# A two-layer graph network on one core: earlier reloaded products, a shorter prologue, and the last turn's product taken from its stage

## Chip, cores and metric

One NeuronCore of a Trainium2 chip, one program. The metric is the device time of one execution in microseconds; before the change the median of three runs is 2247.96 (2247.07 to 2251.43). An execution is called by its engines: TensorE (PE), VectorE (DVE), ScalarE (ACT), GpSimd (POOL) and SyncE (SP, which here only starts transfers).

## What is computed

The reference, cut to what matters (N = 6250 nodes of 96 features, E = 200000 edges sorted by dst, 17 edge attributes):

```python
h = jnp.maximum(_layernorm(x), 0.0)
w = jax.nn.relu(edge_attr @ W1.T + b1) @ W2.T + b2      # per edge
agg = jax.ops.segment_sum(w * h[src], dst)              # layer 0
x = x + jax.nn.relu(h @ Ws.T + bs + agg @ Wn.T + bn)
h = jnp.maximum(_layernorm(x), 0.0)
out = jax.ops.segment_sum(h[src] @ W + b, dst)          # layer 1
x = x + out / jnp.clip(deg, 1.0, None)[:, None]
```

## The kernel before

Nodes lie in 49 tiles of 128, in 7 blocks of 7 tiles (`BLOCKS`, `Q`). Edges are processed from the highest dst down, in 196 groups of 1024 (`GROUPS`).

**Prologue.** VectorE centres each block of x (`center`, L1180 to L1184), GpSimd squares it (L720), VectorE sums the squares (`normal_stage`, L1190, L1192), ScalarE takes the root and, tile by tile, scale and relu (`normal_of`, L802), SP stores the block in `node_table` (L517). GpSimd also clears the two accumulators, one part behind each square (`clear_part`, L715). In turn 5 VectorE computes the third part of the first weights and of the edges (L1226, L1205); SP stores these before table blocks 5 and 6. When all seven blocks have landed, GpSimd starts to gather.

**Layer 0, one group at a time.** GpSimd gathers the 1024 source rows by 8 indirect transfers (`gather`, L736) into one of 4 buffers; group g may begin when the product of group g-4 is done (`msg_done`). TensorE: hidden layer (L970), edge weights (L979), then `aggregate` (L1001), a matmul of messages with a one-hot matrix. VectorE multiplies weights and gathered rows (L1491), builds the one-hot (L1262) and adds the sums to `acc[0]` (L1433).

**Layer 1 through counts.** Layer 1 doesn't gather. For every "turn" (34 of them, `TURNS`; a turn covers some groups) TensorE counts how often each source node goes to each of 256 columns of dst nodes (`count`, L992), ScalarE copies the counts to one of two stages (L848), and `keep` writes them to DRAM (`counts_dram`, L855). A turn's counts are 49 tiles of 128 x 256. The sum of a turn is counts times the new features (`parts1_rows`), tile by tile: `apply`, L1014, one matmul of 291 columns per tile and chunk, two chunks (`CHUNKS`). VectorE folds each chunk (L1391), TensorE merges them (L1037), VectorE adds them to `acc[1]` (L1408).

Since edges run from high dst to low, the sums of a block of nodes are final before the loop ends: block 6 after group 16, block 1 after group 124 (`FINAL`); the update of a block (12 VectorE and 4 ScalarE steps) is spread over 9 groups, and its features are there at `READY` = 26, 41, 60, 80, 106, 132 for blocks 6 to 1. Block 0 is updated after the last group.

So a product of turn t with tiles lo to hi can be taken once the turn has closed and the blocks of those tiles are ready. Three kinds exist, in tables that are computed at the top of the file:
- straight from the stage when the turn closes, with the tiles ready by then (30 `EVENTS` without `again`);
- reloaded: counts come back from DRAM into one of two `halves` of 21 tiles, which lie in `acc[0]` over columns of final nodes (`load_again`, L562). 19 of them (`AGAIN`) from slot 134 on, `READY[1] + 1` being the earliest, since both halves need nearly all of `acc[0]`;
- after the last group: 37 items of `LATE`, loaded through a ring of 8 buffers (`load_counts`, L552; `late_apply`).

An event has a slot: TensorE takes one chunk behind `aggregate` of group slot, the other behind that of slot + 1, and the merge in slot + 2. SP issues a reload when it comes to group slot + 2; it runs ahead, held only by `first_ids` (L575, L585), which waits for the product of the group 4 back. The order on every engine is that of the Python loops. Turn 33 closes at group 193 and its 42 tiles are taken in slots 194 and 195.

## Time and profile before

| | |
|---|---|
| runs, median | 2247.96 us |
| profiled execution, its own time | 2243.05 us |
| span of the profile | 2241.2 us |
| TensorE busy, mean granted clock | 1917.7 us (86%), 0.906 |
| VectorE, ScalarE busy | 1634.8 us (73%), 932.4 us (42%) |
| GpSimd busy | 1528.8 us (68%) |

Times in the views are microseconds from the start of the span; the granted clock is a share of 2.4 GHz. A row of the timeline gives start, length, engine, line, operation, operands and count; in brackets stands how long the engine was idle before it and what released it. "Issue" means that it waited for nothing that the profile shows.

### The profile page before, as it was taken

How to read it: one execution, taken by the hardware profiler on the slowest of the kernel's cores; microseconds unless marked ns; L12 is line 12 of the kernel's file. 1: busy time of each engine (PE TensorE's matmuls, PEld its weight loads, DVE VectorE, ACT ScalarE, POOL GpSimd, SP SyncE). 2: the span in 40 equal slices, each digit the busy share in tenths (PEclk: the TensorE clock that was granted, in tenths of full speed). 3: DMA queues.
4: the chain of work that ended last, by engine and by line, in shares of the span. 5: the costliest groups of instructions: out<-in, count | busy, mean ns of one | idle time of the engine just before them, and what ended most of it. 6: DMA issues, size and time to landing. Idle time of an engine off the chain costs nothing.

```text
span 2241.2 us, 44092 instructions
## 1 busy us (share of the span) xinstructions
PE 1917.7 (86%) x13883; PEld 1432.3 (64%) x13884; DVE 1634.8 (73%) x5009; ACT 932.4 (42%) x1611; POOL 1528.8 (68%) x1605
## 2 busy tenths in 40 slices
PE   0877989899899989888898888999998998768997
PEld 0765555566666666666666666776776777656776
DVE  7878878787787777776776668777677888764445
ACT  3213656666565555554455334333333343330001
POOL 5777777777777777777777777777777777772000
PEclk9966999999899999999989888999999999888997
DMA  5433655535444343343433433444444444334651
GB/s 142 125 92 74 199 181 175 183 114 157 119 113 145 110 137 101 88 116 89 107 83 81 105 80 101 130 121 136 115 121 129 122 127 122 104 112 145 244 183 44
DMA packets 175746, 278.55 MB, mean 124 GB/s; under 512 B 89063, under 2 KB 129303, under 8 KB 168266
## 3 DMA queue, kind: packets, MB, share of 16 engines
q1 hardware_dynamic: 120620, 140.18, 19.9%
q0 software_dynamic: 50016, 76.92, 16.4%
q10 hardware_dynamic: 4896, 58.72, 6.8%
q8 instruction: 118, 1.93, 0.4%
q14 instruction: 96, 0.79, 0.1%
HBM read 185.63 MB, written 90.04 MB: 123 GB/s over the span
## 4 chain that ended last, share of the span: by engine, by line
POOL 59%; issue 21%; PE 11%; DVE 5%; DMA 2%; POOLq 1%; DVEq 0%; ACT 0%; SPq 0%
POOL gat L736 58%; PE apply_ps L1014 2%; PE count_ps L1014 2%; DMA gat<-node_table,idx 2%; PE hid_ps L1014 2%; PE w_ps L979 1%; PE count_ps L992 1%; PE agg_ps L1037 1%; PE agg_ps L1001 1%; DMA idx<-src_ids 1%; PE count_ps L1161 1%; DVE stat L1192 1%; DVE h_all L1420 1%; DVE hot L1391 1%; DVE arena L1491 1%
## 5 line engine op out<-in xcount | busy, mean ns | idle before, releaser
L736 POOL DMA_INDIRECT gat<-node_table,idx x1563 | 1502.4, 961 | 487.3 <-issue 485.5
L848 ACT ACTIVATE stage_words<-count_ps 128x490 f32 (+6 forms) x1208 | 658.1, 545 | 886.2 <-PE count_ps L992 768.9
L979 PE MATMUL w_ps<-w2t_sb,arena 97*128 97x96 f32 x3136 | 487.2, 308 | 225.4 <-DVE arena L1491 223.4
L1420 DVE TENSOR_SCALAR h_all<-iota,num_now 128x490 f16<-128x490 f16 (+6 forms) x1568 | 621.6, 396 | 69.8 <-PE count_ps L992 62.5
L979 PEld LDWEIGHTS w_ps<-w2t_sb,arena 97*128 97x128 f32 x3136 | 461.5, 222 | 284.8 <-DVE arena L1491 262.9
L992 PE MATMUL count_ps<-h_all 128*128 128x490 f16 (+6 forms) x2416 | 576.7, 346 | 22.0 <-ACT stage_words L848 15.2
L1422 DVE TENSOR_SCALAR h_all<-iota,num_now 128x256 f16<-128x256 f16 (+1 forms) x1568 | 448.0, 286 | 0.0
L1491 DVE TENSOR_TENSOR arena<-w_ps,gat 128x768 f32<-128x768 f32 x196 | 186.9, 954 | 253.6 <-DMA gat<-node_table,idx 253.3
L992 PEld LDWEIGHTS count_ps<-h_all 128*128 128x128 f16 x2416 | 225.4, 108 | 216.9 <-issue 110.6
L1001 PEld LDWEIGHTS agg_ps<-hot,arena 128*96 128x96 f32 x3136 | 318.4, 177 | 22.7 <-issue 9.8
L1001 PE MATMUL agg_ps<-hot,arena 128*96 128x96 f32 x3136 | 323.2, 260 | 0.0
L783 ACT ACTIVATE arena<-hid_ps 96x1024 f32<-96x1024 f32 x196 | 199.3, 1017 | 107.6 <-PE hid_ps L970 103.7
L970 PE MATMUL hid_ps<-arena 54*96 54x512 bf16 x1176 | 192.5, 439 | 53.4 <-DMA arena<-edge_parts 53.4
L1014 PE MATMUL apply_ps<-parts_rows,stage_words 128*128 128x291 bf16 x1659 | 219.8, 288 | 0.0
L1014 PEld LDWEIGHTS apply_ps<-parts_rows,stage_words 128*128 128x128 f16 x1659 | 161.5, 97 | 52.5 <-issue 0.4
L1262 DVE TENSOR_TENSOR hot<-w_ps,rel 128x768 f32<-128x768 f32 x196 | 185.9, 949 | 6.9 <-PE w_ps L979 6.6
L970 PEld LDWEIGHTS hid_ps<-arena 54*96 54x96 bf16 x1176 | 62.4, 131 | 144.4 <-issue 129.4
L1391 DVE TENSOR_REDUCE merge_rows<-apply_ps 128x97 f32<-128x291 f32 x98 | 44.8, 457 | 99.2 <-PE apply_ps L1014 99.0
L1014 PE MATMUL apply_ps<-parts_rows,acc 128*128 128x291 bf16 x861 | 114.5, 287 | 0.0
L1014 PEld LDWEIGHTS apply_ps<-parts_rows,acc 128*128 128x128 f16 x861 | 83.4, 97 | 25.8
L1408 DVE TENSOR_TENSOR acc<-acc,agg_ps 97x128 f32 (+1 forms) x172 | 57.9, 337 | 37.6 <-issue 19.7
L932 ACT ACTIVATE stage_words<-acc 97x896 f32<-97x896 f32 x7 | 6.5, 947 | 164.8 <-DVEq L1654 154.0
(163 smaller groups left out, 1013.0 us busy)
## 6 DMA issues: line engine op xcount, KB each, us to landing
acc<-counts_dram SPq DMA_DIRECT2D x22, 1344.0 KB, 7.7
gat<-node_table,idx POOLq DMA_INDIRECT x1563
edge_parts<-arena SPq DMA_DIRECT2D x196, 108.0 KB
arena<-edge_parts SPq DMA_DIRECT2D x392, 54.0 KB
arena<-edge_flat SPq DMA_DIRECT2D x49, 288.0 KB
counts_dram<-stage_words ACTq DMA_DIRECT2D x5, 2688.0 KB
counts_dram<-stage_words ACTq DMA_DIRECT2D x4, 3136.0 KB
stage_words<-counts_dram SPq DMA_DIRECT2D x9, 1344.0 KB, 6.7
```

The costliest lines, as they stand in the source:

```text
L736: pool.indirect_dma_start(gat[s][:, j, :], None, table[0], bass.IndirectOffsetOnAxis(ap=idx[s][:, j:j + 1], axis=0)).then_inc(gat_in[s], 16)
L783: nc.scalar.activation(hid[0:D, :], hid_ps[0:D, :], ACT.Relu).then_inc(relu_done, 1)
L848: nc.scalar.activation(stages[t % 2][:, :, bass.ds(at_column + part * x.nodes, x.nodes)], count_ps[fill % BANKS][:, 0:x.keys].rearrange("p ...
L970: last = nc.tensor.matmul(hid_ps[0:D, half * HALF:(half + 1) * HALF], w1_rows[rows, k, :], ea[s][rows, :], start=(k == 0), stop=(k == K3 - 1))
L979: last = nc.tensor.matmul(w_ps[:, j, 0:D], hid[:, j * P:(j + 1) * P], w2t_sb[:, :], start=True, stop=True)
L992: last = nc.tensor.matmul(count_ps[fill % BANKS][:, 0:x.keys].rearrange("p (q r) -> p q r", q=Q), low_hot(v, tile, part * P, (part + 1) * ...
L1001: last = nc.tensor.matmul(agg_ps[0:D, 0:W], msg[g % 2][:, j, :], hot32[g % 2][:, j, :], start=(j == 0), stop=(j == J - 1))
L1014: last = nc.tensor.matmul(bank, counts[:, tile - lo, m * P:(m + 1) * P], parts1_rows[:, tile, 0:R * D1], start=(tile == lo), stop=(tile == ...
L1262: nc.vector.tensor_tensor(to, iota_ps.unsqueeze(1).to_broadcast(shape), rel[:, g, :].unsqueeze(2).unsqueeze(3).to_broadcast(shape), ALU.is ...
L1420: nc.vector.tensor_scalar(key_hot(v, tile, x), iota16[:, 0:x.keys].rearrange("p (q r) -> p q r", q=Q), now[:, 0, j:j + 1], None, ALU.is_equal)
L1422: last = nc.vector.tensor_scalar(low_hot(v, tile, 0, x.parts * P), iota16[:, 0:x.parts * P], now[:, 1, j:j + 1], None, ALU.is_equal)
L1491: nc.vector.tensor_tensor(msg[g % 2], w_ps[:, :, 0:D], gat[s], ALU.mult).then_inc(msg_done, 1)
```

## The change

- **Reloads.** The lower addresses of final nodes are freed last, so the upper half (`halves[1]`, over blocks 4 to 6) is used as soon as block 4 is ready, from slot 62 on, and the lower one after `READY[1]` as before. A loop picks at each free slot the closed turn with the most tiles outside, up to 21 and at least 14, and keeps slots clear in which a block's products go to the same bank. This gives 32 reloaded products in place of 19: 14 in slots 62 to 131, 18 in slots 134 to 180.
- **Last turn.** Turn 33 has no event any more. Its 42 tiles are the first item of `LATE` (`STAGED`), read from the stage after block 0's products. The second stage's two ring buffers are free only behind it.
- **`LATE`** has 35 items: the staged one, 9 of 14 tiles and 25 of 7. Before it had 13 of 21, 8 of 14 and 16 of 7. Loads are one fewer than items.
- **Prologue.** GpSimd clears 3200 columns of `acc[1]` at the start and nothing between its squares; VectorE clears the rest (6464 and 3360 columns) behind the group bounds and the update's buffer `xb` later. The last block's relu is one VectorE instruction. The third parts of weights and edges, and their transfers, follow the seven table stores. SP sends the bounds one group earlier.

```diff
@@ -59,3 +59,2 @@
 MID = 4
-AGAIN = 19
@@ -140,20 +139,40 @@
 HALF_TILES = 21
-LEFT = [(t, TILES - EARLY[t] - n * HALF_TILES) for n in range(2) for t in range(TURNS) if TILES - EARLY[t] - (n + 1) * HALF_TILES >= Q]
-EVENTS = [Event(t, TILES - EARLY[t], TILES, CLOSE[t] + 1) for t in range(TURNS) if EARLY[t]]
+CLEARED = 3200
+STAGED = (TURNS - 1, TILES - EARLY[-1], TILES)
+EVENTS = [Event(t, TILES - EARLY[t], TILES, CLOSE[t] + 1) for t in range(TURNS - 1) if EARLY[t]]
 TAKEN = {e.slot + m for e in EVENTS for m in range(CHUNKS)}
-AT = READY[1] + 1
-for n in range(AGAIN):
-    while AT in TAKEN or AT + 1 in TAKEN:
+OPEN = {1: READY[4], 0: READY[1]}
+OUTSIDE = [TILES - EARLY[t] for t in range(TURNS)]
+LOADS = [0, 0]
+USED = [-S, -S]
+AT = READY[4] + 1
+while AT < GROUPS - 7:
+    clash = {AT, AT + 1} & TAKEN or any(u in (AT + 1, AT + 2) for u in UPDATE.values())
+    now = [u for u in OPEN if AT > OPEN[u] and AT >= USED[u] + S]
+    lowest = Q * min(k for k in READY if READY[k] < AT)
+    closed = [t for t in range(TURNS - 1) if CLOSE[t] + S <= AT]
+    sizes = [min(HALF_TILES, OUTSIDE[t] - lowest) for t in closed]
+    if clash or not now or max(sizes) < 2 * Q:
         AT += 1
-    t, hi = LEFT[n]
-    EVENTS.append(Event(t, hi - HALF_TILES, hi, AT, n))
+        continue
+    t = sizes.index(max(sizes))
+    u = min(now, key=lambda u: USED[u])
+    EVENTS.append(Event(t, OUTSIDE[t] - sizes[t], OUTSIDE[t], AT, (u, LOADS[u])))
+    OUTSIDE[t] -= sizes[t]
+    LOADS[u] += 1
+    USED[u] = AT
     AT += CHUNKS
 EVENTS.sort(key=lambda e: e.slot)
-AGAINS = [e for e in EVENTS if e.again is not None]
+AGAINS = [[e for e in EVENTS if e.again is not None and e.again[0] == u] for u in range(2)]
 JOBS = CHUNKS * len(EVENTS)
 REST = [min(e.lo for e in EVENTS if e.turn == t) if any(e.turn == t for e in EVENTS) else TILES for t in range(TURNS)]
-LATE = []
-for t, hi in LEFT[AGAIN:]:
-    LATE.append((t, hi - HALF_TILES, hi))
-    REST[t] = hi - HALF_TILES
+REST[-1] = STAGED[1]
+LATE = [STAGED]
+for t in range(TURNS - 1):
+    while REST[t] > HALF_TILES:
+        LATE.append((t, REST[t] - HALF_TILES, REST[t]))
+        REST[t] -= HALF_TILES
 LATE += [(t, 0, REST[t]) for t in range(TURNS)]
@@ -511,7 +531,2 @@
                 sp.wait_ge(normal_done, it + 1)
-                if it == 5:
-                    sp.wait_ge(w1_ready, 1)
-                    sp.dma_start(w1_parts, w1_split[:, :, :]).then_inc(w1_out, 16)
-                    store_edges(0)
-                    load_edges(1)
                 sp.dma_start(nodes(table[0][it * Q * P:(it + 1) * Q * P, :]), h_sb[:, it * Q:(it + 1) * Q, 0:D]).then_inc(table_out, 16)
@@ -523,2 +538,6 @@
+            sp.wait_ge(w1_ready, 1)
+            sp.dma_start(w1_parts, w1_split[:, :, :]).then_inc(w1_out, 16)
+            store_edges(0)
+            load_edges(1)
             sp.wait_ge(w1_out, 16)
@@ -530,2 +549,3 @@
                     sp.wait_ge(root_out, 16 * BLOCKS)
+                    sp.wait_ge(xb_zeroed, 1)
                 if n > 0:
@@ -549,3 +569,3 @@
-                t, lo, hi = LATE[r]
+                t, lo, hi = LATE[r + 1]
                 sp.wait_ge(counts_out[t % 2], 16 * (t // 2 + 1))
@@ -556,9 +576,10 @@
-                if e.again > 1:
-                    sp.wait_ge(applied, CHUNKS * (EVENTS.index(AGAINS[e.again - 2]) + 1))
+                u, n = e.again
+                if n > 0:
+                    sp.wait_ge(applied, CHUNKS * (EVENTS.index(AGAINS[u][n - 1]) + 1))
                 else:
-                    sp.wait_ge(dve_up, (BLOCKS - 2) * DVE_STEPS + 2)
+                    sp.wait_ge(dve_up, ORDER.index(4 if u else 1) * DVE_STEPS + 2)
                 sp.wait_ge(counts_out[e.turn % 2], 16 * (e.turn // 2 + 1))
-                sp.dma_start(halves[e.again % 2].rearrange("p t n -> p (t n)"),
-                             counts_dram[e.turn, :, e.lo * CW:e.hi * CW]).then_inc(again_in[e.again % 2], 16)
+                sp.dma_start(halves[u][:, 0:e.hi - e.lo, :].rearrange("p t n -> p (t n)"),
+                             counts_dram[e.turn, :, e.lo * CW:e.hi * CW]).then_inc(again_in[u], 16)
@@ -567,3 +588,3 @@
                 sp.wait_ge(counts_out[u], 16 * (TURNS // 2))
-                sp.wait_ge(applied, early_jobs(TURNS - 2 + u))
+                sp.wait_ge(applied, early_jobs(TURNS - 2) if u == 0 else JOBS + CHUNKS)
@@ -614,4 +635,4 @@
                     for r in range(4):
-                        if r == 2:
-                            sp.wait_ge(applied, CHUNKS * (EVENTS.index(AGAINS[-1]) + 1))
+                        if r >= 2:
+                            sp.wait_ge(applied, CHUNKS * (EVENTS.index(AGAINS[r - 2][-1]) + 1))
                         load_counts(r)
@@ -620,3 +641,3 @@
                 first_ids(g)
-                if g == 1:
+                if g == 0:
                     bounds()
@@ -640,2 +661,3 @@
                 load_counts(r)
+            store_block(BLOCKS - 1, ORDER[-1])
             stage_done_with(1)
@@ -643,5 +665,4 @@
                 load_counts(r)
-            store_block(BLOCKS - 1, ORDER[-1])
-            for r in range(RING, len(LATE)):
-                sp.wait_ge(applied, JOBS + CHUNKS * (r - RING + 1))
+            for r in range(RING, len(LATE) - 1):
+                sp.wait_ge(applied, JOBS + CHUNKS * (r - RING + 2))
                 load_counts(r)
@@ -702,2 +723,4 @@
                                pattern=[[-1, P]], channel_multiplier=1).then_inc(pool_consts, 1)
+            pool.memset(gat[0], 0.0).then_inc(acc_ready, 1)
+            pool.memset(acc_rows[1][:, 0:CLEARED], 0.0).then_inc(acc_ready, 1)
             pool.iota(iota16[:, :], [[1, HALF]], base=0, channel_multiplier=0,
@@ -707,11 +730,2 @@
-            pool.memset(gat[0], 0.0).then_inc(acc_ready, 1)
-            pool.memset(xb[:, :, :], 0.0).then_inc(acc_ready, 1)
-            def clear_part(n):
-                rows, part = acc_rows[n % 2], (W + NPAD + W) // 4
-                width = rows.shape[1]
-                pool.memset(rows[:, n // 2 * part:width if n // 2 == 3 else (n // 2 + 1) * part], 0.0).then_inc(acc_ready, 1)
             for it in range(BLOCKS):
@@ -720,3 +734,2 @@
                 pool.tensor_tensor(xc[:, it * Q:(it + 1) * Q, :], rows, rows, ALU.mult).then_inc(squared, 1)
-                clear_part(it)
                 if it == 2:
@@ -726,3 +739,2 @@
                     pool.tensor_tensor(edge_rows, edge_rows, edge_split[:, 0, :], ALU.subtract).then_inc(edge_rest, 1)
-            clear_part(BLOCKS)
             for x in SECTIONS:
@@ -730,3 +742,3 @@
                           allow_small_or_imprecise_dtypes=True).then_inc(unit_consts, 1)
-            pool.wait_ge(acc_ready, 10)
+            pool.wait_ge(acc_ready, 2)
             pool.wait_ge(table_out, 16 * BLOCKS)
@@ -814,4 +826,2 @@
                     edge_second(0)
-            normal_of(BLOCKS - 1)
             def transpose_of(it, m):
@@ -1023,4 +1033,5 @@
                 else:
-                    pe.wait_ge(again_in[e.again % 2], 16 * (e.again // 2 + 1))
-                    counts = halves[e.again % 2]
+                    u, load = e.again
+                    pe.wait_ge(again_in[u], 16 * (load + 1))
+                    counts = halves[u]
                 pe.wait_ge(dve_up, parts_wait(e.lo))
@@ -1084,4 +1095,4 @@
                 job = JOBS + CHUNKS * r + m
-                if m == 0:
-                    pe.wait_ge(counts_in[r % RING], 16 * (r // RING + 1))
+                if r > 0 and m == 0:
+                    pe.wait_ge(counts_in[(r - 1) % RING], 16 * ((r - 1) // RING + 1))
                 if lo == 0:
@@ -1092,3 +1103,4 @@
                     pe.wait_ge(count_copied, FILL0[GROUPS])
-                apply(job, banks[(2 * r + m) % len(banks)], ring[r % RING], (lo, hi), m)
+                counts = ring[(r - 1) % RING] if r > 0 else stages[t % 2][:, lo:hi, :]
+                apply(job, banks[(2 * r + m) % len(banks)], counts, (lo, hi), m)
@@ -1223,6 +1235,2 @@
                     normal_end(turn - 2)
-                if turn == 5:
-                    dve.wait_ge(w1_step, 3)
-                    nc.vector.tensor_tensor(w1_split[:, 2, :], w1b_sb, w1_split[:, 1, :], ALU.subtract).then_inc(w1_ready, 1)
-                    edge_third(0)
             normal_stage(BLOCKS - 1)
@@ -1230,2 +1238,10 @@
             normal_end(BLOCKS - 1)
+            dve.wait_ge(dve_norm, BLOCKS)
+            dve.wait_ge(normal_done, BLOCKS - 1)
+            h = h_sb[:, (BLOCKS - 1) * Q:TILES, 0:D]
+            nc.vector.scalar_tensor_tensor(h, h, 0.0, stat[:, 3, (BLOCKS - 1) * Q:TILES].unsqueeze(2).to_broadcast([P, Q, D]),
+                                           ALU.max, ALU.mult).then_inc(normal_done, 1)
+            dve.wait_ge(w1_step, 3)
+            nc.vector.tensor_tensor(w1_split[:, 2, :], w1b_sb, w1_split[:, 1, :], ALU.subtract).then_inc(w1_ready, 1)
+            edge_third(0)
@@ -1242,2 +1258,4 @@
             dve.wait_ge(bounds_ready, 1)
+            nc.vector.memset(acc_rows[0], 0.0).then_inc(acc_ready, 1)
+            nc.vector.memset(acc_rows[1][:, CLEARED:FRONT + NPAD + CW], 0.0).then_inc(acc_ready, 1)
             dve.wait_ge(weights_in, 128)
@@ -1382,2 +1400,3 @@
                 nc.vector.memset(stage_words[1], 0.0).then_inc(stages_zeroed, 1)
+                nc.vector.memset(xb[:, :, :], 0.0).then_inc(xb_zeroed, 1)
                 step(nc.vector.memset(parts1_rows[:, :, R * D1:PW], 0.0))
@@ -1477,3 +1496,3 @@
             edge_third(1)
-            dve.wait_ge(acc_ready, 10)
+            dve.wait_ge(acc_ready, 4)
             for g in range(GROUPS + 1):
```

SP in the prologue. Before:

```order
L517 DMA node_table<-h_all 128x7x96 x5
L514 DMA w_parts<-merge_rows 18x288
L504 DMA edge_parts<-arena 32x3x576 x4
L508 DMA arena<-edge_flat 128x576
L517 DMA node_table<-h_all 128x7x96 x2
L521 DMA arena<-w_parts 54x1x288 x2
L585 DMA arena<-edge_parts 54x512 x4
L589 DMA bounds_dram<-bnd 98x3x2
```

And now:

```order
L532 DMA node_table<-h_all 128x7x96 x7
L540 DMA w_parts<-merge_rows 18x288
L524 DMA edge_parts<-arena 32x3x576 x4
L528 DMA arena<-edge_flat 128x576
L536 DMA arena<-w_parts 54x1x288 x2
L606 DMA arena<-edge_parts 54x512 x2
L610 DMA bounds_dram<-bnd 98x3x2
```

The seven table stores now stand ahead of the weights' and the edges' transfers, and the bounds follow the edge rows of one group instead of two.

TensorE, group 62 and the start of 63 (`apply_ps` is written by `apply`; `stage_words` is a stage, `acc` a reloaded half). Before:

```order
L992 MATMUL count_ps<-h_all 128x392 x4
L1037 MATMUL agg_ps<-merge_rows 97x128
L1037 MATMUL agg_ps<-merge_rows 97x224
L1001 MATMUL agg_ps<-hot_0,arena 96x96 x8
L992 MATMUL count_ps<-h_all 128x392 x4
L979 MATMUL w_ps<-w2t_sb,arena 128x96 x4
L992 MATMUL count_ps<-h_all 128x392 x4
L979 MATMUL w_ps<-w2t_sb,arena 128x96 x4
L992 MATMUL count_ps<-h_all 128x392 x4
L970 MATMUL hid_ps<-arena 96x512 x6
```

And now:

```order
L1002 MATMUL count_ps<-h_all 128x392 x4
L1048 MATMUL agg_ps<-merge_rows 97x128
L1048 MATMUL agg_ps<-merge_rows 97x224
L1011 MATMUL agg_ps<-hot_0,arena 96x96 x8
L1002 MATMUL count_ps<-h_all 128x392 x4
L1024 MATMUL apply_ps<-parts_rows,acc 128x291 x21
L989 MATMUL w_ps<-w2t_sb,arena 128x96 x4
L1002 MATMUL count_ps<-h_all 128x392 x4
L989 MATMUL w_ps<-w2t_sb,arena 128x96 x4
L1002 MATMUL count_ps<-h_all 128x392 x4
```

Behind the last count matmuls of group 62 a chunk of 21 matmuls on a reloaded half is added; group 63 has the other.

TensorE at the end. Before:

```order
L979 MATMUL w_ps<-w2t_sb,arena 128x96 x8
L1001 MATMUL agg_ps<-hot_0,arena 96x96 x8
L1014 MATMUL apply_ps<-parts_rows,stage_words 128x291 x42
L1001 MATMUL agg_ps<-hot_1,arena 96x96 x8
L1014 MATMUL apply_ps<-parts_rows,stage_words 128x291 x42
L1008 MATMUL w_ps<-wnt_sb,acc 128x96 x7
L1037 MATMUL agg_ps<-merge_rows 97x128
L1037 MATMUL agg_ps<-merge_rows 97x224
L1014 MATMUL apply_ps<-parts_rows,stage_words 128x291 x21
L1014 MATMUL hid_ps<-parts_rows,stage_words 128x291 x42
L1037 MATMUL agg_ps<-hot_0 97x128
```

And now:

```order
L989 MATMUL w_ps<-w2t_sb,arena 128x96 x8
L1011 MATMUL agg_ps<-hot_0,arena 96x96 x8
L1011 MATMUL agg_ps<-hot_1,arena 96x96 x8
L1018 MATMUL w_ps<-wnt_sb,acc 128x96 x7
L1024 MATMUL apply_ps<-parts_rows,stage_words 128x291 x42
L1024 MATMUL hid_ps<-parts_rows,stage_words 128x291 x56
L1048 MATMUL agg_ps<-hot_0 97x128
L1048 MATMUL agg_ps<-hot_0 97x224
L1024 MATMUL count_ps<-parts_rows,stage_words 128x291 x21
L1048 MATMUL agg_ps<-hot_1 97x128
L1048 MATMUL agg_ps<-hot_1 97x224
```

The 42 matmuls on the stage move from ahead of the last aggregation and behind it to behind block 0's products; of the 56 in one row 42 are the staged product's second chunk and 14 the first chunk of the next item, (turn 0, tiles 0 to 14).

## Rows read from the trace of the kernel before

**Rows 1.** The page: the chain that ended last, and the costliest group.
```profile
POOL 59%; issue 21%; PE 11%; DVE 5%; DMA 2%; POOLq 1%; DVEq 0%; ACT 0%; SPq 0%
...
L736 POOL DMA_INDIRECT gat<-node_table,idx x1563 | 1502.4, 961 | 487.3 <-issue 485.5
```

**Rows 2.** Timeline of GpSimd: the first and the last gather.
```profile
53.17 1.12 POOL L736 DMA_INDIRECT gat<-node_table,idx  x1 [11.19 <-issue]
...
2030.70 0.94 POOL L736 DMA_INDIRECT gat<-node_table,idx  x1 [0.30 <-issue]
```

**Rows 3.** Waits of VectorE, 690 to 1330: total, times, longest.
```profile
DVE arena L1491 <- DMA gat<-node_table,idx: 106.0, 53, 4.6
```

**Rows 4.** Timeline: product of group 0, first gather of 4; the same of 14, 18.
```profile
66.13 0.95 DVE L1491 TENSOR_TENSOR arena<-w_ps,gat 128x768 f32<-128x768 f32 x1
...
88.08 0.94 POOL L736 DMA_INDIRECT gat<-node_table,idx  x1 [0.31 <-issue]
...
212.93 0.94 DVE L1491 TENSOR_TENSOR arena<-w_ps,gat 128x768 f32<-128x768 f32 x1
...
233.15 0.95 POOL L736 DMA_INDIRECT gat<-node_table,idx  x1 [0.30 <-issue]
```

**Rows 5.** Timeline of the prologue.
```profile
33.91 0.85 DVE L1180 TENSOR_REDUCE stat<-stage_words 128x7 f32<-128x672 f32 x1
...
36.65 3.46 DVE L1192 TENSOR_SCALAR stat<-stat 128x7 f32<-128x7 f32 x1
37.18 2.90 POOL L715 MEMSET acc<- 128x1616 f32 x2
...
42.21 3.81 ACT L802 ACTIVATE h_all<-h_all,stat 128x96 f32<-128x96 f32 x14
...
46.85 1.05 SPq L517 DMA_DIRECT2D node_table<-h_all  x2
...
60.48 0.26 DVE L1249 CAST merge_rows<-hot 128x196 f32<-128x196 int32 x1 [10.88 <-DMA hot<-bounds_dram]
```

**Rows 6.** Timeline: a clear on VectorE and a gather beside it.
```profile
200.85 5.29 DVE L1382 MEMSET stage_words<- 128x6272 f32 x1 [1.26 <-issue]
...
201.91 0.94 POOL L736 DMA_INDIRECT gat<-node_table,idx  x1 [0.30 <-issue]
```

**Rows 7.** Windows: length, busy (x) of PE, PEld, DVE, ACT, POOL, granted clock, DMA share, GB/s.
```profile
803.14:813.36 10.22, 10.06 (x83) 7.64 (x83) 7.75 (x25) 5.12 (x9) 7.78 (x9) 1.00 0.23 51
...
700.00:900.00 200.00, 181.31 (x1326) 128.82 (x1324) 150.59 (x456) 113.49 (x193) 152.06 (x158) 0.94 0.42 119
1500.00:1700.00 200.00, 187.89 (x1508) 146.96 (x1507) 148.71 (x488) 67.33 (x113) 151.53 (x160) 0.96 0.44 123
```

**Rows 8.** Timeline of TensorE behind the last gather; two merges of each size of item.
```profile
2042.56 1.70 PE L1008 MATMUL w_ps<-wnt_sb,acc 96*128 96x96 f32 x14
...
2057.97 4.92 PE L1014 MATMUL count_ps<-parts_rows,stage_words 128*128 128x291 bf16 x21
...
2088.04 0.76 PE L1037 MATMUL agg_ps<-hot 128*97 128x128 f32 x4
...
2093.89 0.76 PE L1037 MATMUL agg_ps<-hot 128*97 128x128 f32 x4
...
2110.57 0.76 PE L1037 MATMUL agg_ps<-hot 128*97 128x128 f32 x4
...
2114.66 0.76 PE L1037 MATMUL agg_ps<-hot 128*97 128x128 f32 x4
...
2203.16 0.81 PE L1037 MATMUL agg_ps<-hot 128*97 128x128 f32 x4 [0.32 <-DVE hot L1391]
...
2206.05 0.81 PE L1037 MATMUL agg_ps<-hot 128*97 128x128 f32 x4 [1.21 <-DVE hot L1391]
```

**Rows 9.** Timeline of VectorE: the last product; the last step of block 0's update.
```profile
2033.18 0.96 DVE L1491 TENSOR_TENSOR arena<-w_ps,gat 128x768 f32<-128x768 f32 x1 [4.73 <-DMA gat<-node_table,idx]
...
2058.24 0.86 DVE L1473 TENSOR_TENSOR parts_rows<-rb,parts_rows 128x672 bf16<-128x672 f32 x1 [0.84 <-ACT parts_rows L872]
```

9 lines of the change are left out of this document (5 added, 4 removed).

## Prediction

> **What bounds the kernel now.** I read the chain of waits and the groups first. GpSimd holds 59% of the chain, nearly all of it in one line, the gather L736, which runs 1563 times with a mean of 961 ns and sits idle only on its own issue [rows 1]. A gather of 0.94 us and an issue gap of 0.30 make 1.25, so eight of them set a pace of 10.0 to 10.1 us for each of the 196 groups. The first starts at 53.17 and the last at 2030.70 [rows 2]: 53 us of prologue, a stream of 1978.5 us, and 209.6 us from its end (2031.64) to the end of the span. In the stream the others wait for GpSimd and not the other way: from 690 to 1330 us VectorE's product L1491 waited 53 times, 106.0 us in all, for gathered rows [rows 3]. So three lengths add up, and I cost each edit in the length that it touches.
>
> How far may the others fall behind before GpSimd waits? It may gather group g once the product of group g-4 is done. The tightest case is group 18: its first gather is at 233.15, and the product of group 14 ended at 213.87 [rows 4]. That leaves 19.3 us. Later it is more.
>
> **Prologue.** The chain is VectorE's centring, GpSimd's square, ScalarE's root and relu, SP's table stores, then the gather. While GpSimd clears an accumulator, VectorE's smallest instruction is held: a 128x7 TENSOR_SCALAR from 36.65 lasts 3.46 us and ends with two memsets of together 2.90 [rows 5], so one memset is 1.45. The terms:
> - Clears off GpSimd: six turns with one memset each. VectorE's own work and the square that stays in front fill part of it; I take 1.2 us a turn, 7 us, and 2.9 for the last pair: 10.
> - The rest of the first weights and of the edges leaves turn 5. VectorE's 128x7 op of turn 4 ends near 30.4, the next reduction starts at 33.91 [rows 5]: 3.5.
> - Seven of the last 14 relus (3.81 us in all) go to one VectorE instruction; the block product of the same shape there takes 0.86 (the tail's step in [rows 9]): 1.9 minus 0.86, but ScalarE's last roots then end sooner too. I take 1.5.
> - SP: the last relus end at 46.02, but both table stores go out between 46.85 and 47.90 [rows 5], behind edge transfers. In the new order all seven stores stand together (first place of the order): 1.4.
> - Landing: the first gather comes 5.3 us after the last store. Without edge traffic in front it may be between nothing and 2.3 us less; I take 0.6.
>
> Together 17 us, bounds 14 and 20. The first gather should start near 36.
>
> What is late next? The first product needs the weight rows, the group bounds and now two clears on VectorE of 6464 and 3360 columns. A clear of 6272 takes 5.29 [rows 6], so these take 8.3 us. They stand where VectorE waited 10.88 us for the bounds, until 60.48 [rows 5], so they are half covered: I expect the first product near 55 to 57 instead of 66.13. It then lags the gathers by some 8 us more. At group 4 the slack was 88.08 - 67.08 = 21.0 us [rows 4] and falls to 13: covered. If nothing drained up to group 18, 11 us would be left there.
>
> The Trainium skill, SBUF — State Buffer, SBUF: two separate sides, speaks against this move: VectorE in a two-port mode and GpSimd exclude each other for a whole instruction, and a gather's descriptors can't be written meanwhile. The trace doesn't agree for a memset on VectorE: beside the one at 200.85 a gather keeps 0.94 us [rows 6]. [...]
>
> **The stream.** Fourteen reloaded products (28 runs of 21 or 14 matmuls) now lie in slots 62 to 131, where none was (second place of the order). Two merges of 21-tile items are 5.85 us apart [rows 8]: 42 matmuls at 0.125 and 0.6 of merge. Fourteen events have 287 tiles, so 72 us of matmuls and 8 of merges: 80 us of TensorE against the 106 us in which the group loop waited for gathers [rows 3]. In detail: a group with a 21-tile chunk takes TensorE 10.22 us, 10.06 of it busy, at a granted clock of 1.00 [rows 7], so without the chunk 7.6. Slots 60 to 79 need 20 x 7.6 + 189 tiles x 0.25 + 9 x 0.6 + 1.7 for block products = 206 us against 202 of gathers: 4 us late. Slots 80 to 99, with count matmuls of 343 and 294 columns instead of 392, break even, and from 100 on it recovers. With a starting lag of 6 us the peak is some 15, inside the slack. Slots 132 to 182 get lighter: 308 reloaded tiles instead of 399. From 700 to 900 us TensorE is 181.31 busy at a clock of 0.94; from 1500 to 1700, where reloads are densest, 187.89 at 0.96, and GpSimd keeps its pace in both [rows 7].
>
> On SP a reload waits for the last product out of the same half, 4 groups earlier, and the next group's ids and edges are queued behind it. SP runs some five groups ahead and the wait costs it about one; the kernel before does the same from slot 134 on. On VectorE each event adds some 2.5 us: 35 us over 700 in which it is 75% busy [rows 7]. Stream: 0, bounds -2 and +20.
>
> **After the last gather.** Before, TensorE applies 42 tiles between the last two aggregations and again after them, and block 0's products follow at 2042.56 [rows 8]. Now the aggregation follows at once on the last product of L1491 (2033.18 to 2034.14 [rows 9]). TensorE comes from idling and its clock may be low, so I give the aggregation 3 us and the block products 3.3, twice the 1.70 of the row: they end near 2041 instead of 2044.3. The update of block 0 takes 15 us as before (its last step ends at 2059.1 [rows 9]). The staged product, 10.5 us, runs beside it and hides, but the next item now begins at tile 0 and waits for the update: near 2055.5, where its counterpart began at 2057.97 [rows 8]. That is 2.5 us.
>
> From there cost goes by item. Merges are 5.85 us apart for 21 tiles, 4.10 for 14 and 2.88 for 7 [rows 8]; the last is VectorE's pace, since 14 matmuls and a merge are 2.35. Before: 12 x 5.85 + 8 x 4.10 + 16 x 2.88 = 149.1, and the trace has 148.9 (2057.97 to 2206.86). After: 9 x 4.10 + 25 x 2.88 = 108.9. That is 40 us less; at TensorE's price alone the 196 tiles would give 49, so 9 are lost to short items. The end (34 us) stays. Together 42.5 us, bounds 38 and 47.
>
> **Sum.** 17 + 0 + 42.5 = 59.5 us less. The profiled execution took 2243.05, so 2183.5; the median of the runs is 4.91 higher, so about **2188 us**. No change means within 0.2%, about what a measurement of this kernel can tell.
>
> **Rivals.**
> - TensorE becomes the bound in slots 62 to 131. If a loaded group needs 0.7 us more than I reckon, 40 of them add 28 us, some 12 past the slack. For it: the group in [rows 7] leaves TensorE 0.16 us idle. Against: the 106 us of waiting. 2188 + 12 = 2200.
> - The clears on VectorE hold up the gathers after all: 2188 + 8 = 2196. [...]
> - The prologue gives little, because the square alone still holds VectorE or the stores land no sooner. Gain 5 instead of 17: 2200.
> - Slower: under the denser load TensorE's clock is granted at its lower level (1.2 GHz). A 21-tile chunk then costs 4.92 [rows 8] instead of 2.63 and a loaded group 17 to 20 us instead of 10.2. Each such group loses at least 7, so with 20 us of slack and 60 of gain it decides from about twelve more such groups on: 2250 to 2300. Against: the densest stretch has the highest clock [rows 7].
> - The change isn't what its few words say: the table holds 32 reloaded products before the end, not 48. The sum goes by the table, so this moves nothing in it.
>
> **Chances.** Forecast 0.66 (its own range 2180 to 2196), TensorE bound 0.18, clears 0.07, prologue 0.05, slower clock 0.04. The range 2177 to 2205 holds the forecast with its bounds, the second and third rival and most of the first. Faster 0.95, same 0.01, slower 0.04.
>
> **What would show it.** First gather at 34 to 39. Gathers still idle only on issue, and a stream 1978 us long. VectorE's wait for gathers from 690 to 1330 down from 106 to about 30. TensorE from 700 to 900 above 190 busy at 0.95 or more. After the last gather some 167 us, with TensorE idle for 3 to 5 us between the staged product and the next item, then merges 4.1 and 2.9 apart. It is wrong if GpSimd waits for products between groups 62 and 131, or if the tail's items keep another pace.

## The result and the profile after

The changed kernel takes 2194.63 us (median, 2193.15 to 2201.97) against 2247.52 beside it: a ratio of 0.977, 95% interval 0.974 to 0.979. Forecast were 2188 and a range of 2177 to 2205. The profiled execution took 2195.85 us; its span is 2194.0, its mean granted clock 0.920.

By stages (first gather; from there to the end of the last gather; from there to the end of the span):

| | first gather | stream | behind it |
|---|---|---|---|
| before [rows 2] | 53.17 | 1978.5 | 209.6 |
| after | 37.55 | 1983.95 | 172.5 |
| forecast | 36 | 1978.5 | 167.1 |

The page of the changed kernel: the chain and the costliest group, as in [rows 1].

```profile
POOL 56%; issue 21%; PE 10%; DVE 7%; DMA 3%; ACT 1%; POOLq 1%; DVEq 1%; SPq 0%; ACTq 0%
...
L748 POOL DMA_INDIRECT gat<-node_table,idx x1563 | 1508.0, 965 | 483.9 <-issue 480.8
```

GpSimd sets the pace as before, and it still idles on issue alone. But its 1563 gathers are busy for 1508.0 us instead of 1502.4: they got 4 ns longer on average, 5.6 us in all, and that is the 5.5 us by which the stream got longer.

The timeline of the prologue and of the first product, to be held against [rows 4, 5]; a row gives start, length, engine, line, operation, operands, count.

```profile
15.80 17.37 SPq L532 DMA_DIRECT2D node_table<-h_all  x7
...
17.66 1.31 POOL L734 TENSOR_TENSOR stage_words<-h_all 128x672 f32<-128x672 f32 x1
17.77 1.92 DVE L1196 TENSOR_TENSOR h_all<-stage_words,stat 128x672 f32<-128x672 f32 x1
...
31.93 0.86 DVE L1242 SCALAR_TENSOR_TENSOR h_all<-h_all,stat 128x672 f32<-128x672 f32 x1 [1.73 <-ACT h_all L814]
...
37.55 1.12 POOL L748 DMA_INDIRECT gat<-node_table,idx  x1 [7.93 <-issue]
...
40.58 5.45 DVE L1259 MEMSET acc<- 128x6464 f32 x1 [1.41 <-issue]
...
41.46 0.95 POOL L748 DMA_INDIRECT gat<-node_table,idx  x1 [0.30 <-issue]
...
57.52 0.95 DVE L1510 TENSOR_TENSOR arena<-w_ps,gat 128x768 f32<-128x768 f32 x1
```

The last table store goes out at 33.2 and the first gather starts 4.4 us later (5.3 before). A gather beside the clear keeps 0.95 us. The first product comes at 57.52, just past the 55 to 57 forecast.

Waits of VectorE from 690 to 1330, and windows (columns as in [rows 7]):

```profile
DVE arena L1510 <- DMA gat<-node_table,idx: 67.6, 32, 5.5
...
DVE merge_rows L1410 <- PE apply_ps L1024: 65.7, 41, 3.6
```

```profile
700.00:900.00 200.00, 190.28 (x1453) 139.30 (x1452) 151.28 (x460) 108.68 (x185) 151.64 (x159) 0.97 0.48 146
...
1500.00:1700.00 200.00, 176.41 (x1386) 137.57 (x1385) 146.12 (x479) 64.78 (x108) 151.54 (x160) 0.94 0.42 118
```

The wait for gathers fell from 106.0 to 67.6, not to 30. TensorE's clock from 700 to 900 rose from 0.94 to 0.97 and GpSimd's pace stayed (151.64 busy, 152.06 before).

Windows of the edge-weight products alone (tile `w_ps`; busy time of PE, PEld and DVE, then clock and DMA), before and now:

```profile
690.00:1330.00 640.00, 154.35 (x1008) 145.85 (x1008) 120.72 (x128) 0.91 0.39 102
...
690.00:1330.00 640.00, 140.58 (x1016) 134.83 (x1016) 118.44 (x126) 0.96 0.44 128
```

Nearly the same work takes 13.8 us less at the higher clock.

Timeline behind the last gather; [rows 8, 9] are the counterpart. First the last aggregation as it was before, then the changed kernel:

```profile
2035.95 1.52 PE L1001 MATMUL agg_ps<-hot,arena 128*96 128x96 f32 x16
```

```profile
2020.56 0.94 POOL L748 DMA_INDIRECT gat<-node_table,idx  x1 [0.30 <-issue]
2023.11 0.96 DVE L1510 TENSOR_TENSOR arena<-w_ps,gat 128x768 f32<-128x768 f32 x1 [5.49 <-DMA gat<-node_table,idx]
...
2024.28 2.88 PE L1011 MATMUL agg_ps<-hot,arena 128*96 128x96 f32 x16 [6.29 <-DVE acc L1452]
...
2027.69 3.30 PE L1018 MATMUL w_ps<-wnt_sb,acc 96*128 96x96 f32 x14 [0.53 <-DVE acc L1452]
...
2030.79 7.80 PE L1024 MATMUL apply_ps<-parts_rows,stage_words 128*128 128x291 bf16 x42
...
2038.43 5.42 PE L1024 MATMUL hid_ps<-parts_rows,stage_words 128*128 128x291 bf16 x42
...
2040.12 0.76 ACT L878 ACTIVATE parts_rows<-xb 128x672 bf16<-128x672 f32 x1 [1.87 <-DVE xb L1483]
2043.88 0.46 DVE L1410 TENSOR_REDUCE hot<-hid_ps 128x97 f32<-128x291 f32 x1 [3.79 <-PE hid_ps L1024]
...
2044.90 0.85 DVE L1488 TENSOR_TENSOR rb<-xb,parts_rows 128x672 f32<-128x672 f32 x1
...
2047.56 3.56 PE L1024 MATMUL hid_ps<-parts_rows,stage_words 128*128 128x291 bf16 x14 [3.71 <-issue]
...
2057.88 0.81 PE L1048 MATMUL agg_ps<-hot 128*97 128x128 f32 x4 [0.33 <-DVE hot L1410]
...
2060.76 0.81 PE L1048 MATMUL agg_ps<-hot 128*97 128x128 f32 x4 [0.32 <-DVE hot L1410]
...
2082.90 0.76 PE L1048 MATMUL agg_ps<-hot 128*97 128x128 f32 x4
...
2087.00 0.76 PE L1048 MATMUL agg_ps<-hot 128*97 128x128 f32 x4
```

Two things to see. After 6.29 us of idling TensorE takes 2.88 for the last aggregation (1.52 before), 3.30 for the block products (1.70) and 7.80 for the staged product's first chunk (5.42 at full clock). The granted clock is 0.50, the 1.2 GHz level, from 2024.28 to 2031 and 0.68 on average in that chunk. After 3.71 us of idling it is 0.50 again, and the next item's first chunk takes 3.56 (14 matmuls take 1.92 at full clock). And the update's step L1488 could start at 2040.9, when ScalarE is done, but starts at 2044.90: VectorE has the fold of the staged product's second chunk in front of it. TensorE idles 3.71 in front of the next item, and from there on the items keep 4.10 and 2.88: both as reckoned.

### The profile page after: what moved, and what is told of

Same layout as the page of the kernel before. It is cut to its first block, busy times and chain, and to the rows that moved or that the text cites. A ratio compares the mean times of both kernels' runs of the same rounds, so it can differ in the third digit from the quotient of the medians.

```text
span 2194.0 us, 44371 instructions
## 1 busy us (share of the span) xinstructions
PE 1894.7 (86%) x13923; PEld 1418.8 (65%) x13924; DVE 1653.8 (75%) x5083; ACT 931.7 (42%) x1604; POOL 1525.4 (70%) x1597
## 4 chain that ended last, share of the span: by engine, by line
POOL 56%; issue 21%; PE 10%; DVE 7%; DMA 3%; ACT 1%; POOLq 1%; DVEq 1%; SPq 0%; ACTq 0%
POOL gat L748 56%; PE apply_ps L1024 2%; PE count_ps L1002 2%; DMA gat<-node_table,idx 2%; PE w_ps L989 1%; PE agg_ps L1011 1%; PE hid_ps L1024 1%; DVE h_all L1439 1%; DVE hot L1410 1%; DVE acc L1427 1%; PE hid_ps L980 1%; PE count_ps L1024 1%; DMA arena<-edge_flat 1%; PE count_ps L1173 1%; ACT stage_words L858 1%
## 5 line engine op out<-in xcount | busy, mean ns | idle before, releaser
L748 POOL DMA_INDIRECT gat<-node_table,idx x1563 | 1508.0, 965 | 483.9 <-issue 480.8
L989 PE MATMUL w_ps<-w2t_sb,arena 97*128 97x96 f32 x3136 | 470.4, 300 | 196.3 <-DVE arena L1510 194.8
L989 PEld LDWEIGHTS w_ps<-w2t_sb,arena 97*128 97x128 f32 x3136 | 447.2, 216 | 248.5 <-DVE arena L1510 226.6
L1002 PE MATMUL count_ps<-h_all 128*128 128x490 f16 (+6 forms) x2416 | 567.2, 342 | 20.9 <-ACT stage_words L858 13.5
L1441 DVE TENSOR_SCALAR h_all<-iota,num_now 128x256 f16<-128x256 f16 (+1 forms) x1568 | 447.9, 286 | 0.0
L1510 DVE TENSOR_TENSOR arena<-w_ps,gat 128x768 f32<-128x768 f32 x196 | 186.7, 952 | 233.9 <-DMA gat<-node_table,idx 233.6
L795 ACT ACTIVATE arena<-hid_ps 96x1024 f32<-96x1024 f32 x196 | 199.3, 1017 | 113.6 <-PE hid_ps L980 108.1
L1024 PE MATMUL apply_ps<-parts_rows,stage_words 128*128 128x291 bf16 x1561 | 208.3, 289 | 0.0
L1280 DVE TENSOR_TENSOR hot<-w_ps,rel 128x768 f32<-128x768 f32 x196 | 185.8, 948 | 7.4 <-PE w_ps L989 7.1
L1024 PEld LDWEIGHTS apply_ps<-parts_rows,stage_words 128*128 128x128 f16 x1561 | 152.5, 98 | 50.2
L1024 PE MATMUL apply_ps<-parts_rows,acc 128*128 128x291 bf16 x1225 | 164.2, 287 | 0.0
L1024 PEld LDWEIGHTS apply_ps<-parts_rows,acc 128*128 128x128 f16 x1225 | 118.8, 97 | 38.0
L1410 DVE TENSOR_REDUCE merge_rows<-apply_ps 128x97 f32<-128x291 f32 x122 | 55.8, 457 | 108.5 <-PE apply_ps L1024 105.7
L1427 DVE TENSOR_TENSOR acc<-acc,agg_ps 97x128 f32 x192 | 64.6, 337 | 46.1 <-issue 21.8
```

Of the source, the lines that this page charges most:

```text
L748: pool.indirect_dma_start(gat[s][:, j, :], None, table[0], bass.IndirectOffsetOnAxis(ap=idx[s][:, j:j + 1], axis=0)).then_inc(gat_in[s], 16)
L795: nc.scalar.activation(hid[0:D, :], hid_ps[0:D, :], ACT.Relu).then_inc(relu_done, 1)
L989: last = nc.tensor.matmul(w_ps[:, j, 0:D], hid[:, j * P:(j + 1) * P], w2t_sb[:, :], start=True, stop=True)
L1002: last = nc.tensor.matmul(count_ps[fill % BANKS][:, 0:x.keys].rearrange("p (q r) -> p q r", q=Q), low_hot(v, tile, part * P, (part + 1) * ...
L1024: last = nc.tensor.matmul(bank, counts[:, tile - lo, m * P:(m + 1) * P], parts1_rows[:, tile, 0:R * D1], start=(tile == lo), stop=(tile == ...
L1280: nc.vector.tensor_tensor(to, iota_ps.unsqueeze(1).to_broadcast(shape), rel[:, g, :].unsqueeze(2).unsqueeze(3).to_broadcast(shape), ALU.is ...
```

## Experiments

Times are medians; the kernel before took 2246.4 to 2250.5 beside them. The changed kernel is called "the change" here. Since one execution's stream varies (last experiment), I read effects of a few microseconds from the stage that an edit touches.

### Undoing one part

**The old prologue in the change.**

```diff
+                clear_part(it)
...
+                if it == 5:
+                    sp.wait_ge(w1_ready, 1)
...
-            nc.vector.memset(acc_rows[0], 0.0).then_inc(acc_ready, 1)
```

> The changed kernel with the whole prologue of the kernel before. Theory (three lengths that add up): the first gather is back at 53.2 us instead of 37.55, the stream from the first to the last gather and the stretch behind it stay as they are in the changed kernel (1984 and 172.5 us), so 2194.6 + 15.6 = 2210 us. If the clears on VectorE also lengthened gathers beside them (groups 0 to 13 took 147.7 us instead of 146.2), the stream gets up to 1.5 us shorter and the time is 2208.5. Rival (the prologue gives little, because the first product and not the first gather counts): under 2200.

2210.79 us (ratio 0.983, 0.981 to 0.985). First gather at 52.84, stream 1981.6, 170.3 behind. The prologue is worth its own length, 15 to 16 us, as the theory had it; the rival is out.

**Only the clears back on GpSimd** (`clear_part` behind each square; stores, third parts and last relu as changed).

> The changed kernel, only the clears of the accumulators and of the update's buffer are back on GpSimd, one part behind each square; stores, third parts and the last relu stay as changed. By the terms of the prediction the clears are worth 10 us, the rest 7, and together they measured 15.6: first gather at 46 to 48 us, time 2203 to 2205. Rival 1: the clears are worth nearly all, since the square alone held VectorE little: first gather at 51 or later, 2208 or more. Rival 2: the order of the stores is worth most: first gather at 42 or earlier, under 2200.

2203.63 us (0.980, 0.978 to 0.981), first gather:

```profile
45.42 1.12 POOL L754 DMA_INDIRECT gat<-node_table,idx  x1 [7.91 <-issue]
```

So the clears are worth 45.42 - 37.55 = 7.9 us and the rest 53.17 - 45.42 = 7.7. Neither rival holds, and the first gather comes 0.6 us ahead of what was expected; the forecast had 10 and 7.

**Turn 33's product back in slots 194 and 195.** (Both folds of the first tail item stand behind block 0's update here, and not between its steps.)

```diff
-STAGED = (TURNS - 1, TILES - EARLY[-1], TILES)
-EVENTS = [Event(t, TILES - EARLY[t], TILES, CLOSE[t] + 1) for t in range(TURNS - 1) if EARLY[t]]
+EVENTS = [Event(t, TILES - EARLY[t], TILES, CLOSE[t] + 1) for t in range(TURNS) if EARLY[t]]
```

> The changed kernel, but turn 33's product is an event in slots 194 and 195 again and no item of the tail; the folds of the first tail item stand behind the update. Theory of the prediction: the block products end 3 us later against the last gather, so the first tail item starts later, and TensorE has idled for over 10 us before it: 1 to 4 us slower than the changed kernel, 2196 to 2199. Rival (in the changed kernel TensorE idles 6.3 us before the last aggregation and pays for it with a low clock in the aggregation, the block products and the staged product, and VectorE's fold of that product stands ahead of the update's last steps): this version is as fast or faster, 2191 to 2195, with the last aggregation at 1.5 us instead of 2.9.

2195.50 us (0.976, 0.974 to 0.978), and 170.7 behind the last gather: the same as the change within 0.2%. Both stories were half right. The aggregation is back at 1.52 us, but the block products end 12.8 us after the last gather instead of 9.5. Then block 0's update takes 12.3 us with no fold between its steps, where the executions with the change's tail need 15.1 to 16.5. The next item starts 25.1 us after the last gather, in the change 24.6 to 26.1. What staging wins ahead of the update, it loses inside it.

**The reloads alone** (the old prologue, and turn 33's product in the loop with the folds behind the update, as in the run above).

> The kernel before with only the new table of reloaded products (the old prologue, and turn 33's product in slots 194 and 195). If the parts add up, it is the changed kernel plus 15.6 us of prologue plus what the last turn's product is worth (1 to 4): 2211 to 2214, 34 to 37 us faster than the kernel before. Rival (the parts help each other: the shorter prologue is only worth its length when TensorE has room, or the tail's items keep another pace without the staged product): outside 2208 to 2217.

2211.61 us (0.983, 0.982 to 0.985), 170.2 behind the last gather against 209.6. The parts add up. The table of reloads carries the 39 us of the tail. Some of that may be the moved folds: with them out of the way block 0's update takes 12.2 us instead of 14.8, and the next item waits for it.

### What the tail lost

**The fold behind the update.**

```diff
-            fold(JOBS + 1, 1, banks[1])
             select_nodes(len(EVENTS), LATE[0][0], 1)
             rests(n, k)
             thirds(n, k)
+            fold(JOBS + 1, 1, banks[1])
```

> The changed kernel; on VectorE only the fold of the staged product's second chunk moves behind the last two steps of block 0's update. Without folds between its steps that update took 12.3 us (kernel with the last turn's product in the loop: block products end 12.8 us after the last gather, next item begins at 25.1), in the changed kernel 15.3 to 16.5, because the fold waits for a product that ends 20.9 us or more after the last gather. Theory (the fold in front holds the update): the next item begins 21.5 us after the last gather instead of 24.6 to 26.1, TensorE idles under 1 us in front of it and keeps its clock: 3 to 4 us faster than the changed kernel, about 2191. Rival (the update is bound by its own chain over VectorE, ScalarE and the store of x): no change, 2194 to 2196.

2191.65 us (0.974, 0.973 to 0.976); 165.9 behind the last gather. Timeline:

```profile
2042.70 0.76 ACT L878 ACTIVATE parts_rows<-xb 128x672 bf16<-128x672 f32 x1 [1.78 <-DVE xb L1483]
...
2043.49 0.86 DVE L1488 TENSOR_TENSOR rb<-xb,parts_rows 128x672 f32<-128x672 f32 x1 [0.18 <-ACT parts_rows L878]
```

L1488 now starts when ScalarE is done; the update ends 21.8 us after the last gather, and the next item's chunk joins the staged product without a gap at full clock (one row of 56 matmuls, 7.17). The theory holds: 4 to 5 us in the stage, 3.0 by the medians.

**28 matmuls of the staged product ahead of the last aggregation.**

```diff
+                if g == GROUPS - 2:
+                    pe.wait_ge(folded, JOBS)
+                    pe.wait_ge(count_copied, FILL0[GROUPS])
+                    for tile in range(STAGED[1], STAGED[1] + AHEAD):
+                        nc.tensor.matmul(banks[0], stages[(TURNS - 1) % 2][:, tile, 0:P], parts1_rows[:, tile, 0:R * D1],
+                                         start=(tile == STAGED[1]), stop=False)
```

> The changed kernel; the first 28 of the 42 matmuls of the staged product's first chunk run between the last two aggregations, where TensorE idled 6.3 us. Theory (the low granted clock behind that idling costs time): last aggregation 1.5 us instead of 2.9, block products 1.7 instead of 3.3, the rest of the staged product ends 13 to 14 us after the last gather and its fold holds nothing, so the next item begins 19 us after the last gather instead of 24.6 to 26.1: 5 to 6 us faster, about 2189, less 1 or 2 if TensorE now falls to the low clock in the 5 us of idling in front of that item. Rival (the added matmuls stand in the way of the last aggregation, or the clock falls all the same): no change or up to 2 us slower, 2194 to 2197.

2191.99 us (0.975, 0.973 to 0.977); 164.8 behind the last gather, some 5.5 less than in four other executions with the change's tail (169.5 to 170.5; a fifth has 167.6, for a reason that stands under the next experiment). Timeline:

```profile
2019.72 3.86 PE L1093 MATMUL apply_ps<-parts_rows,stage_words 128*128 128x291 bf16 x28
...
2023.67 1.60 PE L1012 MATMUL agg_ps<-hot,arena 128*96 128x96 f32 x16
...
2025.80 1.80 PE L1019 MATMUL w_ps<-wnt_sb,acc 96*128 96x96 f32 x14 [0.53 <-DVE acc L1459]
...
2039.57 3.56 PE L1025 MATMUL hid_ps<-parts_rows,stage_words 128*128 128x291 bf16 x14 [4.96 <-issue]
```

With work in front, the aggregation takes 1.60 and the block products 1.80, at a granted clock of 1.00 from 2023.67 to 2027.6 (0.50 in the change): the 1.3 and 1.5 us were the low clock, and the added matmuls cost nothing. After 4.96 us of idling the next item is slow again, 3.56 at 0.50. The medians show 2.6 of the 5.5; at four executions each that is not a contradiction.

**Four bases in one register load.** Ahead of each addition to `acc[1]` VectorE loads from SBUF into a register the column at which the turn's sums begin.

```diff
-                base = dve.value_load(turn_base[0:1, t:t + 1], min_val=0, max_val=FRONT + NPAD)
+                if event > len(EVENTS):
+                    if t % S == 0:
+                        dve.load(bases[0:min(S, TURNS - t)], turn_base[0:1, t:min(t + S, TURNS)])
+                    base = dve.snap(bases[t % S], min_val=0, max_val=FRONT + NPAD)
```

> The changed kernel; in the tail VectorE loads the columns of four turns' sums into registers at once instead of one before each addition. In items of 7 tiles VectorE idles 0.7 to 1.0 us on issue in front of the addition to acc, of 2.88 us per item, and its own work is 2.4 us; TensorE's price is 2.35. Theory (the register load in front of each addition sets the pace of short items): merges of 7-tile items 2.4 to 2.5 us apart three times in four, 25 items gain 8 to 11 us: 2184 to 2187. Rival (VectorE's pace is its own work and the way from fold to merge and back, as the prediction had it: 'VectorE's pace'): merges stay 2.8 to 2.9 apart, 2193 to 2196.

2186.69 us (0.973, 0.971 to 0.974), 160.0 behind the last gather. Two merges of 7-tile items:

```profile
2147.14 0.81 PE L1048 MATMUL agg_ps<-hot 128*97 128x128 f32 x4
...
2149.53 0.76 PE L1048 MATMUL agg_ps<-hot 128*97 128x128 f32 x4
```

Merges of short items mostly stand 2.40 to 2.66 apart (2.83 to 2.89 in the change), those of 14 tiles stay at 4.10. From the staged item's merge to the last it is 100.0 us instead of 108.1. So the 2.88 was not VectorE's work: what stands between two instructions of a queue that TensorE waits for cost 0.3 to 0.5 us an item. In the change's trace that is a register load of 0.30 us and the check of its range, 0.21. The edit loads once in four and checks never, so the two are not told apart; with the load and without the check an item still takes 2.66.

The other 2.3 us of this tail stand behind the last merge. The last addition and ScalarE's first copy of the output, in the change and here:

```profile
2160.62 0.83 DVE L1427 TENSOR_TENSOR acc<-acc,agg_ps 97x128 f32 x2 [1.68 <-PE agg_ps L1048]
2165.08 1.79 ACT L942 ACTIVATE stage_words<-acc 97x896 f32<-97x896 f32 x2 [118.52 <-DVEq L1673]
...
2153.42 0.83 DVE L1432 TENSOR_TENSOR acc<-acc,agg_ps 97x128 f32 x2 [1.13 <-PE agg_ps L1048]
2155.55 1.79 ACT L942 ACTIVATE stage_words<-acc 97x896 f32<-97x896 f32 x2 [106.96 <-DVEq L1678]
```

In between VectorE's queue only loads and checks one number, takes the branch of L1614 and signals that the sums are ready; from the branch to the signal it is 2.8 us in the change and 0.5 here. From the addition's end to the copy it is 3.5 to 3.8 us in eleven traces and 1.3 in three: this one, the one with the edge instructions in three pieces, and the three edits together. All three have another VectorE program, but so have kernels with the long wait; why it is short there stays open. The gain of the register loads is the 8 us of the items, which fits the medians (7.9), and not 10.3.

**First rests on VectorE.** (GpSimd's two subtractions in turn 2 move behind VectorE's last sum of squares, ScalarE's second parts behind its last relus.)

> The changed kernel; the first rests of weights and edges are computed on VectorE behind the last sum of squares instead of on GpSimd in front of the square of turn 3 (there it waited 2.46 us for ScalarE and then took 1.28, and VectorE's centring of turn 4 took 1.92 instead of 0.86). Theory (that wait stands in the chain of the prologue): first gather at 35.7 to 36.3 instead of 37.55, the first product no later than 58.5, the time 1.2 to 1.8 us less. Rival (the store of the last block and its landing set the first gather, or the rest on VectorE takes back what it gives): first gather at 37.3 or later, no change.

2196.49 us (0.977, 0.975 to 0.979). First gather at 36.70, 0.85 us earlier: between theory and rival. From the third on every turn now takes 3.33 us from centring to centring; in the change the held one (its row: 17.77, 1.92) ends 4.1 us after the one before. So the wait had cost 0.8 us, and not the 1.2 to 1.8 that were expected. In the time it can't be seen.

### The stream

**Each reloaded chunk in slots 62 to 131 twice.**

```diff
-                apply(job, banks[0], counts, (e.lo, e.hi), m)
+                apply(job, banks[0], counts, (e.lo, e.hi), m, 2 if e.again is not None and e.slot < READY[1] else 1)
```

> The changed kernel, but TensorE takes each chunk of the 14 reloaded products in slots 62 to 131 twice in a row (the second pass starts the sum afresh, so the result stays): 28 chunks, 574 more matmuls, 72 us at 0.125. In the changed kernel product g lags its gathers by 10 us at most (group 80) and GpSimd would wait from a lag of about 29 on; VectorE still waited 67.6 us for gathers between 690 and 1330, 15 of them before group 100. Theory (TensorE's load is free up to the slack, and only what goes beyond it reaches the stream): 18 of the chunks lie before group 104, 47 us, less 15 of waits, on a lag of 4: the peak comes to 30 to 36 us, GpSimd waits 0 to 10 us for products in groups 84 to 104, the time is 2194 to 2205, and the granted clock in the stretch stays at 0.95 or more. Rival 1 (TensorE bounds the stretch already): 30 us or more slower, GpSimd waits from group 70 on. Rival 2 (a denser load lowers the clock to its 1.2 GHz level): over 2250, clock under 0.8 in the stretch.

2200.78 us (0.978, 0.976 to 0.980): 6 us for 574 more matmuls. The windows of its trace:

```profile
690.00:870.00 180.00, 175.87 (x1388) 129.99 (x1388) 130.85 (x401) 93.51 (x160) 136.68 (x143) 1.00 0.44 137
...
1070.00:1330.00 260.00, 249.44 (x2057) 191.69 (x2056) 189.77 (x598) 119.58 (x221) 191.87 (x198) 0.99 0.40 116
```

The densest load has the highest clock, 0.99 to 1.00, so the rival of a slower clock is out. TensorE as the bound is out too: product g lags its gathers by 25 us at most (group 101), and 4.5 us of slack are left (group 99). And yet GpSimd waits once. Its rows, and SP's before it:

```profile
1090.22 1.10 POOL L748 DMA_INDIRECT gat<-node_table,idx  x1 [0.30 <-issue]
1099.22 0.95 POOL L748 DMA_INDIRECT gat<-node_table,idx  x1 [7.89 <-DMA idx<-src_ids]
```

```profile
1072.34 0.70 SPq L606 DMA_DIRECT2D arena<-edge_parts  x2
1090.53 0.35 SPq L566 DMA_DIRECT2D x_dram<-xb  x1
1090.98 0.38 SPq L583 DMA_DIRECT2D acc<-counts_dram  x1
1091.40 0.46 SPq L596 DMA_DIRECT2D idx<-src_ids  x1
```

SP stood from 1073 to 1090.5 at the store of block 2's update, which came late because VectorE and TensorE were late, and the ids of group 104 were queued behind it. In the change SP stands at the same store too, from 1054 to 1066, without reaching GpSimd. So the slack is not spent at the product four groups back but at SP's queue. The size was forecast (0 to 10), the place was not.

**The edge instructions in three pieces.** In the traces some gathers take 1.2 to 1.6 us. Timeline of the change around one:

```profile
739.22 0.75 DVE L1217 TENSOR_TENSOR arena<-arena 128x576 bf16<-128x576 f32 x1
739.25 1.53 POOL L748 DMA_INDIRECT gat<-node_table,idx  x1 [0.30 <-issue]
```

The gather ends at 740.78, 0.81 us after the instruction's end. 40 of the change's gathers end so behind an L1213 or L1217; they exceed 0.94 by 16.9 us, out of 30.6 for all gathers (before: 36 and 12.4, out of 25.6).

```diff
-                nc.vector.tensor_tensor(edge_rows, edge_rows, edge_split[:, 0, :], ALU.subtract).then_inc(edge_rest, 1)
+                for c in range(0, HALF + 64, PIECE):
+                    last = nc.vector.tensor_tensor(edge_rows[:, c:c + PIECE], edge_rows[:, c:c + PIECE],
+                                                   edge_split[:, 0, c:c + PIECE], ALU.subtract)
+                last.then_inc(edge_rest, 1)
```

> The changed kernel; the rest and the third part of the edges on VectorE (128x576, both operands in SBUF, 0.75 us, 98 in all) are done in three pieces of 192 columns. In the traces a gather that begins while such an instruction runs ends 0.81 us after it instead of 0.94 after its own start: 40 of the 98 in the changed kernel, 16.9 us in all of the 30.6 by which its gathers are over 0.94. Theory (a gather waits for the end of the one VectorE instruction that runs when it starts): with pieces of 0.3 us the wait is a third of that, 5 to 6 us, the stream from first to last gather 1972 to 1976 us instead of 1982 to 1989 and the time 2183 to 2189. Rival (pieces that follow each other at once hold the gather to the end of the last, or the holding has nothing to do with these instructions): stream 1982 or more, time 2193 to 2198.

2200.44 us (0.978, 0.976 to 0.980), stream 1991 us: no gain, but some 6 us slower, although its tail is short (167.6, by the wait behind the last addition). Timeline:

```profile
618.31 0.89 DVE L1222 TENSOR_TENSOR arena<-arena 128x192 bf16<-128x192 f32 x3
618.31 1.71 POOL L749 DMA_INDIRECT gat<-node_table,idx  x1 [0.31 <-issue]
```

The gather waits for the end of the third piece (619.20) plus 0.82. Pieces that follow at once hold it as one instruction would, and together they are longer (0.89). The first rival is right, the second (that these instructions have nothing to do with it) is not.

**The kernel before once more.**

> The kernel before, unchanged, profiled a second time. From the first to the last gather its first profile has 1978.5 us, 5 to 11 less than every kernel with the new table (1981.6 to 1993). Theory (gathers are lengthened by the VectorE instructions that they happen to meet, so the stream differs from execution to execution; the first profile of before, 2243.05 us against a median of 2247 to 2250, was a short one): this profile has a stream of 1982 to 1987 and a span of 2244 to 2250, with the same prologue (53.2) and the same 209.6 us behind the last gather. Rival (the reloads in slots 62 to 131 lengthen the stream by 5 us or more in every execution): the stream is 1977 to 1980 again.

2247.17 us against 2246.36 (ratio 1.0004, 0.9993 to 1.0014). Its stream is 1981.5 us, which is 3.0 more than in the first profile and 0.5 short of what the theory gave; 210.7 behind the last gather. Ten profiles with the new table of reloads (without the two experiments above) have 1981.6 to 1989.3, 1985.5 on average. So a profile's stream varies by several microseconds, and the first one of before was short. But both profiles of before lie under all ten, by 5.5 us on average. The medians less each profile's prologue and tail, an estimate, put the stream 3 us apart. So the reloads probably add some of it; how much is left open by two profiles of before.

### Three edits together

Staged matmuls ahead, bases by four, first rests on VectorE.

> The changed kernel with three of the earlier edits together: 28 matmuls of the staged product ahead of the last aggregation, four bases per register load in the tail, first rests of edges and weights on VectorE. If they add up: stretch behind the last gather 170.3 - 5.5 - 10.3 = 154.5 us, first gather at 36.7, and with a stream of 1984 the time is 2194.6 - 5.5 - 10.3 - 0.9 = 2178 (2175 to 2182). Rival (they overlap: with the register loads gone TensorE sets the pace of the short items and loses to its low clock after idling what the earlier start gives): 2182 to 2187.

2178.99 us (2175.38 to 2181.68), ratio 0.968 (0.966 to 0.970): 16 us faster than the change, first gather at 36.56, 153.6 behind the last gather. The edits add up, 2.3 us of the short wait behind the last addition included, and this is the fastest version.

## Why the prediction was right, and where not

The time and its sign were right, and the prologue and the stream lie inside their bounds. The tail lies just outside by the profile: it gained 37 us where 38 to 47 were stated; in the other executions with this tail it gained 39 to 42. Of the sum's 59.5 us the medians show 52.9 and the two profiles 47.2. Which executions were profiled makes up the difference of the two: that of before was 4.5 us under its median, that of the change 1.2 over. Term by term:

- **Prologue, 17 stated, 15.6 measured.** The clears were over-rated (10, measured 7.9): with them gone the square still holds one of VectorE's small instructions in nearly each turn (0.61 us instead of 0.17), and GpSimd's first rest cost one turn 0.8. The rest was under-rated (7, measured 7.7).
- **What is late next.** First product 57.52 for "55 to 57"; slack at group 4 16.0 for 13; nothing waited. The clears on VectorE did not hold gathers (0.95 us beside them): that rival fails. The prediction took the rule that it quotes to bear on them; that rule speaks of a two-port mode, and no run shows a clear in one. What the Trainium skill states in SBUF — State Buffer, SBUF: two separate sides, holds for another instruction: VectorE with two inputs in SBUF and a GpSimd operation that reads SBUF exclude each other for a whole instruction. The trace agrees for L1217 and the gather, which reads its indices from SBUF and ends 0.81 us after it.
- **The stream, 0 stated, 5.5 measured between the profiles.** This step failed, though inside its bounds. GpSimd never waited for a product. The gathers themselves got longer, 4.5 us of it where they meet VectorE's edge instructions; I had taken their mean of 961 ns as fixed. Some 3 of the 5.5 are the short first profile.
- **TensorE's load, over-rated.** Peak lag 10.2 us (group 80) for "some 15", wait for gathers 67.6 for "about 30". From 690 to 1330 TensorE is busy for 601.9 us instead of 560.0: only 42 more for 80 us of work. The granted clock rose with it; from 1100 to 1300 it went from 0.87 to 0.94. I had added the matmuls at full clock to a busy time that partly ran at the lower one. The rows of `w_ps` show it, 154.35 us before and 140.58 now for the same work, and doubling the load (clock 0.99 to 1.00) agrees.
- **Behind the last gather, 42.5 stated, 37 in the profile, 39 to 40 in the other executions with this tail, 42 in one with the short wait at its end.** The 40 us for the items was the right mechanism and size per item (4.10 and 2.88). Missed were the fold in front of L1488 (the 2.5 us that staging should have given are not there) and, at some 3 us, the staged product's own merge and the low clock in the first item. The row at 2057.97, which the prediction took for the start of its item, is that item's second chunk: the first had run before it, at the end of the 42 matmuls at 2047.33. So the agreement of 149.1 and 148.9 was in part luck: 2.6 us for a chunk that was already done stood for a slow chunk (4.92 instead of 2.79), while the new tail starts its item with both chunks to do. That the 2.88 is "VectorE's pace" was true only of its queue: 0.3 to 0.5 us of it was a register load and its check.
- **Rivals.** TensorE bound: no, not at twice the load either. Clears: no. Little from the prologue: no. Slower clock: no, it rises. The change as it stands in the table, 32 reloads, is what runs.

## What to carry to other kernels

Reckon an added load against the engine's busy time at full clock, not against its busy time: an engine that idles between bursts has room that its busy share hides. When a step moves ahead of a dependent chain, look at what is queued between the chain's own steps on every engine; here 3 us won in front of the update were lost to one fold inside it. And where a queue is waited for, a small register load with its check can cost more than the instruction behind it (0.51 and 0.29 us here).

## What was not expected of the hardware

- A gather that starts while L1213, L1217 or L1488 runs, VectorE instructions with both operands in SBUF, ends 0.81 to 0.83 us after that instruction instead of 0.94 after its own start; three pieces back to back hold it until the last has ended. A memset of 5.45 us and two instructions with one operand in PSUM (L1280, L1510) don't. Both operands in SBUF are not the whole condition: 18 of the change's gathers that start beside L1441, which has one fp16 tensor as input, take 1.01 to 1.07 us.
- The granted clock followed the load: from 690 to 870 and from 1070 to 1330 it was 0.94 and 0.87 before, 0.96 and 0.95 with the reloads, 1.00 and 0.99 with them doubled. After 3.7 to 6.3 us of idling in the tail the next matmuls ran at 0.50, the 1.2 GHz level, and took up to 1.9 times as long (2.88 for 1.52); with 28 matmuls in between they did not.
- One register load with its range check ahead of an addition costs VectorE's queue 0.3 to 0.5 us an item. With four numbers in one load and no check most runs of short items repeat 2.66, 2.40, 2.51, 2.40, so the load seems to cost some 0.2 us once in four.
- Between VectorE's last addition and ScalarE's copy VectorE's queue loads one number and branches. The stretch takes 3.5 to 3.8 us in eleven traces and 1.3 in three, and no engine works in it; the reason is open.
